# First loads by need on two queues, value buffer cleared early, epsilon inside the statistics, later norms on ScalarE, and a new order in a decoder layer

## The edit

- Loads: tiles 0 and 1 and the query/key weights are the first on SyncE's queue, tiles 2 and 3 come on ScalarE's queue behind the constants; the ALiBi table and the bit rows move back.
- The value buffer's first half is zeroed on VectorE, its second half on GpSimd; the cross-attention mask is filled by VectorE.
- Epsilon: each tile's statistics get a third group of count 0, mean 0 and 256 * epsilon, written once, so that the aggregation yields the variance plus epsilon; GpSimd's separate addition goes.
- The second and third norms are scaled on ScalarE instead of GpSimd.
- The factor of the down weights is applied as the spread scales are copied, so the rounding chain of the down weights has 10 passes instead of 11.
- The scheduler's durations, landing times, priorities and patience are new, and so is the order of all engines. The priorities (one per stage, now with a slope over the index) are left out below.

```diff
@@ loads on SyncE's queue
-            for t in range(HALF):
+            for t in range(2):
                 sp.dma_start(x_sb[:, t, :], x_tiles[t]).then_inc(x_loaded[t], 16)
-            sp.dma_start(alibi_sb[:, :], alibi).then_inc(alibi_loaded, 16)
+            sp.dma_start(w_T[:, WQ:WK + 1, :, :], W_qk_T.rearrange("m (i p) o -> p m i o", p=P)).then_inc(qk_loaded, 16)
             sp.dma_start(x_sb[:, HALF:TILES, :], x_tiles[HALF:TILES].rearrange("t p e -> p t e")).then_inc(
                 x_loaded[HALF], 16)
-            sp.dma_start(bit_rows[:, :], bits).then_inc(bits_loaded, 16)
             sp.dma_start(row_biases_all[:, :, :], row_biases.unsqueeze(0).broadcast_to([P, 2, E])).then_inc(
                 bias_loaded, 16)
             sp.dma_start(raw_T[:, :].rearrange("p (c k) -> p c k", c=FC),
                          W_up_T.rearrange("(c p) k -> p c k", p=P)).then_inc(raw_T_loaded, 16)
+            sp.dma_start(bit_rows[:, :], bits).then_inc(bits_loaded, 16)
@@ loads on ScalarE's queue
             act.dma_start(const[:, :], consts).then_inc(const_loaded, 16)
+            for t in range(2, HALF):
+                act.dma_start(x_sb[:, t, :], x_tiles[t]).then_inc(x_loaded[t], 16)
             act.dma_start(bias_cols[:, :], biases).then_inc(bias_cols_loaded, 16)
-            act.dma_start(w_T[:, WQ:WK + 1, :, :], W_qk_T.rearrange("m (i p) o -> p m i o", p=P)).then_inc(qk_loaded, 16)
             act.dma_start(w_T[:, WV:WO + 1, :, :], W_vo_T.rearrange("m (i p) o -> p m i o", p=P)).then_inc(vo_loaded, 16)
+            act.dma_start(alibi_sb[:, :], alibi).then_inc(alibi_loaded, 16)
@@ norms on GpSimd
                     pool.wait_ge(var_ready[n], t + 1)
-                    pool.tensor_scalar(var_eps[:, n, t:t + 1], mean_var[:, n, t, 1:2], LN_EPS, None,
-                                       ALU.add).then_inc(pool_step, 1)
-                    steps += 1
-                    pool.wait_ge(pool_step, steps)
-                    pool.tensor_tensor(rstd[:, n, t:t + 1], var_eps[:, n, t:t + 1], minus_half[:, :],
+                    pool.tensor_tensor(rstd[:, n, t:t + 1], mean_var[:, n, t, 1:2], minus_half[:, :],
                                        ALU.pow).then_inc(rstd_ready[n], 1)
...
-                if stage == "norm" and at[0] != LN1:
...
-                    pool.tensor_scalar(xn[:, ring[t % len(ring)], :], x_sb[:, t, :], rstd[:, n, t:t + 1],
-                                       shift[:, n, t:t + 1], ALU.mult, ALU.add).then_inc(xn_ready[n], 1)
...
-                if stage == "x_fill":
-                    pool.memset(x_mask[:, :, :], OTHER_ROW).then_inc(x_mask_filled, 1)
@@ norms and spread scales on ScalarE
+                if stage == "norm" and at[0] != LN1:
+                    n, t = at
+                    ring = XN_RING[n]
+                    act.wait_ge(shift_ready[n], t + 1)
+                    if t >= len(ring):
+
+                        act.wait_ge(xn_turned[n], t - len(ring) + 1)
+                    act.activation(xn[:, ring[t % len(ring)], :], x_sb[:, t, :], ACT.Identity,
+                                   bias=shift[:, n, t:t + 1], scale=rstd[:, n, t:t + 1]).then_inc(xn_ready[n], 1)
...
-                    act.activation(q_scale[:, i // 4, i % 4 * 512:(i % 4 + 1) * 512], bank[7][:, :],
-                                   ACT.Copy).then_inc(scale_ready, 1)
+                    spread = q_scale[:, i // 4, i % 4 * 512:(i % 4 + 1) * 512]
+                    if i < 4:
+                        act.activation(spread, bank[7][:, :], ACT.Copy).then_inc(scale_ready, 1)
+                    else:
+
+                        act.wait_ge(h_factor_ready, 1)
+                        act.activation(spread, bank[7][:, :], ACT.Copy, scale=w_factor[:, :]).then_inc(scale_ready, 1)
@@ VectorE: rounding, fills, statistics, the factor
+                    if m == DOWN:
+
+                        return dve.tensor_scalar(q_code[:, :].bitcast(U16), scale.bitcast(U16), -1.0, w_bits[:, :],
+                                                 ALU.mult, ALU.add)
...
-                if s == 9:
-                    dve.wait_ge(h_factor_ready, 1)
-                    return dve.tensor_scalar(q_code[:, :], q_x[:, :], w_factor[:, :], None, ALU.mult)
-                return dve.tensor_tensor(w_down_q[:, :, :], q_code[:, :].rearrange("p (c n) -> p c n", c=FC),
+                return dve.tensor_tensor(w_down_q[:, :, :], q_x[:, :].rearrange("p (c n) -> p c n", c=FC),
...
+                if stage == "eps_fill":
+
+                    for first, value in ((6, 0.0), (7, 0.0), (8, E * LN_EPS)):
+                        dve.memset(stats[:, :, :, first:first + 1], value).then_inc(eps_set, 1)
+                    dve.wait_ge(eps_set, 3)
+                if stage == "v2_zero" and at[0] == 0:
+                    dve.memset(v2[:, 0:B // 2, :, :, :], 0.0).then_inc(v2_zeroed[0], 1)
+                    dve.wait_ge(v2_zeroed[0], 1)
+                    for j in range(2):
+                        dve.memset(v2[j * S:(j + 1) * S, 0:B // 2, :, j, D:D + 1], 1.0).then_inc(v2_ones_set[0], 1)
+                if stage == "x_fill":
+                    dve.memset(x_mask[:, :, :], OTHER_ROW).then_inc(x_mask_filled, 1)
...
-                    step(dve.bn_stats(stats[:, n, t, :], x_sb[:, t, :]))
+                    step(dve.bn_stats(stats[:, n, t, 0:6], x_sb[:, t, :]))
                     dve.bn_aggr(mean_var[:, n, t, :], stats[:, n, t, :]).then_inc(var_ready[n], 1)
...
+                    step(dve.tensor_scalar(w_bits[:, :], w_factor[:, :].bitcast(U16)[:, 1:2], float(127 << 7), None,
+                                           ALU.add))
```

More of the change, by code:

```diff
@@ L58 @@
 BUP = 3 * EC
-QUANT_STEPS = {UP: 10, DOWN: 11}
+QUANT_STEPS = {UP: 10, DOWN: 10}
 ATTN_BANK = 4
@@ L65 @@
             (1, 0): ("pool", "pool", "pool", "act"), (1, 1): ("pool", "pool", "pool", "act")}
-K_US = {"act": 0.70, "dve": 0.53, "pool": 0.85}
+K_US = {"act": 0.71, "dve": 0.45, "pool": 0.9}
 HI_ENGINE = ["act" if i < FC else "pool" for i in range(len(BLOCKS))]
@@ L104, in layer_norm @@
         ring = XN_RING[n]
-        add("stats", (n, t), "dve", 0.64, before)
-        add("rstd", (n, t), "pool", 0.86 if n == LN1 else 1.15, [("stats", (n, t))])
+        add("stats", (n, t), "dve", 0.64, before + [("eps_fill", ())])
+        add("rstd", (n, t), "pool", 0.60 if n == LN1 else 0.98, [("stats", (n, t))] + ([("v2_zero", (1,))] if n == LN1 else []))
         reused = [("turn", (n, t - len(ring)))] if t >= len(ring) else []
@@ L110, in layer_norm @@
         else:
-            add("norm", (n, t), "pool", 0.55, [("rstd", (n, t))] + reused)
+            add("norm", (n, t), "act", 0.39, [("rstd", (n, t))] + reused)
         last = ("low", (t,)) if n == LN3 else ("turn_copy", (n, t))
@@ L119, in stages @@
         add(name, at, f"dma {name} {at}", us)
-    add("warm_fill", (), "pool", 0.4)
+    add("warm_fill", (), "pool", 0.53)
+    add("eps_fill", (), "dve", 0.3)
     for i in range(WARM):
@@ L125, in stages @@
     keys = {}
-    add("twin", (), "act", 0.4, [("load_const", ())])
+    add("twin", (), "act", 0.32, [("load_const", ())])
     add("bias_hi", (), "act", 1.1, [("load_alibi", ())])
-    add("bias_lo", (), "dve", 1.15, [("bias_hi", ())])
+    add("bias_lo", (), "dve", 1.22, [("bias_hi", ())])
     add("bo_fold", (), "pe", 0.95, [("load_vo", ()), ("load_biases", ())], [7], ("bo_sum", ()))
@@ L152, in stages @@
             add("v_odd", at, "dve", 0.69, [("v", at), ("v2_zero", (h,))])
-        add("v2_zero", (h,), "pool", 2.5)
-    add("x_fill", (), "pool", 0.96)
-    add("q_bias", (), "dve", 0.2, [("load_biases", ())])
+    add("v2_zero", (0,), "dve", 1.7, [("eps_fill", ())])
+    add("v2_zero", (1,), "pool", 2.4, [("warm_fill", ())])
+    add("x_fill", (), "dve", 0.5)
+    add("q_bias", (), "dve", 0.15, [("load_biases", ())])
     for t in range(TILES):
@@ L161, in stages @@
             left = [("q_copy", (0, c)) for c in range(EC)] + [("k_flat", (0, c)) for c in range(EC)]
-            add("s_bias", (t, r), "pe", 0.55, [("bias_lo", ()), ("twin", ())] + left, [r], ("s_sub", (EC * t + r,)))
+            add("s_bias", (t, r), "pe", 0.50, [("bias_lo", ()), ("twin", ())] + left, [r], ("s_sub", (EC * t + r,)))
         add("scores", (t,), "pe", 1.1, [("s_bias", (t, r)) for r in range(EC)] + [("q_copy", (h, c)) for c in range(EC)] +
@@ L174, in stages @@
         reused = [("attn_turn", (t - 2,))] if t >= 2 else []
-        add("pv", (u,), "pe", 0.75, [("prob_copy", (u,))] + values + reused, [4], ("normalise", (u,)))
-        add("normalise", (u,), "dve", 0.50, [("pv", (u,))])
+        add("pv", (u,), "pe", 0.70, [("prob_copy", (u,))] + values + reused, [4], ("normalise", (u,)))
+        add("normalise", (u,), "dve", 0.53, [("pv", (u,))])
     for t in range(TILES):
@@ L186, in stages @@
         add("x_exp", (t,), "act", 0.50, [("x_max", (t,))] + ([("x_prob_T", (t - 2,))] if t >= 2 else []))
-        add("x_prob_T", (t,), "pe", 0.28, [("x_exp", (t,))], [6], ("x_prob_copy", (t,)))
```

(86 more changed lines are left out.)

## The computation

```python
x = x + self_attention(layernorm(x))        # 16 heads of 16, causal, ALiBi bias, biases on q, k, v, out
x = x + cross_attention(layernorm(x), ctx)  # one head of 256, scores / 16, masked keys, no projections
x = x + ffn(layernorm(x))                   # 256 -> 1024, gelu (tanh form), -> 256

def layernorm(x): return (x - mean(x)) / sqrt(var(x) + 1e-5)
def ffn(x):       # both weights rounded to MXFP4: blocks of 32 rows share a power of two, codes 0 .. 6
    return gelu(x @ dequant(up) + up_bias) @ dequant(down) + down_bias
```

## Where the time went without the edit

| | before |
|---|---|
| time, median of 2 runs | 141.67 us (141.58 to 141.75) |
| time of the profiled execution | 141.92 us |
| its span in the trace | 139.9 us |
| busy: TensorE, VectorE, ScalarE, GpSimd | 85%, 76%, 54%, 54% |
| TensorE busy from 100 to 120 us | 15.24 of 20 us, granted clock 0.91 |
| TensorE busy from 130 to 140 us | 6.59 of 10 us, granted clock 0.95 |
| bytes moved by DMA | 10.92 MB, mean 78 GB/s; 340 to 405 GB/s from 7 to 21 us |
| landing of the query/key and the value/output weights | 7.6 and 10.2 us after issue at 1.63 and 2.12 us |

### One profiled run, no edit

One profiled execution on the slowest core, in us unless ns is written; L12 is line 12 of the kernel. 1 busy time (PEld: TensorE's weight loads), 2 busy tenths in 40 slices (PEclk: granted clock), 3 DMA queues, 4 the chain that ended last, 5 costly groups with the idle time before them and its releaser, 6 DMA issues. The chain is left out here.

```text
span 139.9 us, 3117 instructions
## 1 busy us (share of the span) xinstructions
PE 118.6 (85%) x1038; PEld 82.3 (59%) x1043; DVE 106.0 (76%) x241; ACT 75.9 (54%) x154; POOL 76.2 (54%) x132
## 2 busy tenths in 40 slices
PE   0046999999999997999999999979863987999991
PEld 0025745854476576766676777754622366798870
DVE  0577367989974798887998998968995958398752
ACT  2242148423788674666567546536991747855530
POOL 8786140209990052272767227887887008786750
PEclk9999999999999999999999999999999599999998
DMA  4899999700090000000000000000000000004022
GB/s 119 278 365 340 405 340 321 294 11 0 0 281 26 2 5 0 0 5 0 0 0 5 0 2 5 0 0 5 0 0 0 0 2 0 5 0 150 7 75 75
DMA packets 8911, 10.92 MB, mean 78 GB/s; under 512 B 1600, under 2 KB 7872, under 8 KB 8768
## 3 DMA queue, kind: packets, MB, share of 16 engines
q1 hardware_dynamic: 7552, 9.54, 20.5%
q10 hardware_dynamic: 1344, 1.19, 2.7%
HBM read 9.68 MB, written 1.05 MB: 77 GB/s over the span
## 5 line engine op out<-in xcount | busy, mean ns | idle before, releaser
L583 POOL TENSOR_SCALAR var_eps<-mean_var 128x1 f32<-128x1 f32 x24 | 9.4, 390 | 37.2 <-DVE mean_var L842 36.5
L1007 PE MATMUL bank<-const,xn 128*128 128x128 f32 x48 | 10.5, 308 | 15.0 <-DVE xn L850 9.2
L1171 PE MATMUL bank<-xn_T,w_T 128*128 128x256 f16 (+1 forms) x96 | 19.0, 328 | 0.8 <-ACT h_sb L756 0.8
L973 DVE SCALAR_TENSOR_TENSOR h_lo<-h_sb,h_factor,h_hi 128x256 f16<-128x256 f32 (+1 forms) x24 | 14.6, 616 | 6.0 <-POOL h_hi L641 4.4
L1007 PEld LDWEIGHTS bank<-const,xn 128*128 128x128 f32 x48 | 5.8, 151 | 19.8 <-issue 19.2
L756 ACT ACTIVATE h_sb<-bank,bias_cols 128x256 f32<-128x256 f32 (+1 forms) x24 | 12.9, 545 | 7.1 <-PE bank L1171 6.7
L587 POOL TENSOR_TENSOR rstd<-var_eps,minus_half 128x1 f32<-128x1 f32 x24 | 14.7, 612 | 2.0
L1188 PE MATMUL bank<-w_down_q,h_hi 128*128 128x256 bf16 x64 | 14.9, 272 | 0.2 <-DVE h_lo L973 0.2
L1188 PE MATMUL bank<-w_down_q,h_lo 128*128 128x256 bf16 x64 | 14.9, 273 | 0.0
L1029 PE MATMUL bank<-xn_T,w_T 128*128 128x512 f32 x32 | 14.7, 600 | 0.0
L841 DVE BATCH_NORM_STATS2 stats<-x_sb 128x6 f32<-128x256 f32 x24 | 10.0, 418 | 5.0 <-DMA x_sb<-in_x_dram 4.9
(11 more groups left out here) (100 smaller groups left out, 265.7 us busy)
## 6 DMA issues: line engine op xcount, KB each, us to landing
raw_T<-in_W_up_T_dram SPq DMA_DIRECT2D x1, 1024.0 KB, 10.9
raw<-in_W_up_dram SPq DMA_DIRECT2D x1, 1024.0 KB, 13.4
ctx_T<-in_ctx_by_feature_dram SPq DMA_DIRECT2D x1, 1024.0 KB, 9.6
ctx_sb<-in_ctx_dram SPq DMA_DIRECT2D x1, 1024.0 KB, 9.7
raw_T<-in_W_down_T_dram SPq DMA_DIRECT2D x1, 1024.0 KB, 6.2
raw<-in_W_down_dram SPq DMA_DIRECT2D x1, 1024.0 KB, 5.4
out_dram<-x_sb SPq DMA_DIRECT2D x8, 128.0 KB, 1.8
x_sb<-in_x_dram SPq DMA_DIRECT2D x4, 128.0 KB, 3.5
```

The costliest lines, as they stand in the source:

```text
L973: dve.scalar_tensor_tensor(out=h_lo[:, i % H_RING, 0:n], in0=h_sb[:, i % H_RING, 0:n], scalar=h_factor[:, :], in1=h_hi[:, i % H_RING, 0:n] ...
L1007: last = pe.transpose(dst[:, c * P:(c + 1) * P], xn[:, ring[t % len(ring)], c * P:(c + 1) * P], ident)
L1171: last = pe.matmul(dst[:, 0:block_columns(i)], w_up_q[:, c, f * P:(f + 1) * P], xn_T16[:, tiles[0]:tiles[-1] + 1, at16:at16 + P], start=(k ...
```

## Measured

Run time went down by 3.2%.

The kernel after takes 137.38 us (median of 11 runs, 136.25 to 139.02) against 141.95 us (10 runs, 141.15 to 144.35) of the kernel before on the same chips: a ratio of 0.968, 95% interval 0.9642 to 0.9718, some 4.5 us faster. Ratios here leave disturbed runs out, three of the six of experiment 6 among them, so they can lie off the quotient of the medians. The profiled execution took 137.02 us, with a span of 135.2 us (139.9 before).

A forecast was written before the change was run, and what follows sets the result against it. TensorE, busy 85% of the span, was taken as the bound, so its idle time counts. Gains of 2.5 (start), 2.0 and 0.4 (norms) and 0.6 (down weights) sum to 5.5 us: 136.2 us, range 132.5 to 139.8.

The forecast's parts named there:

- The total: Whole kernel: 2.5 + 2.0 + 0.4 + 0.6 = 5.5 us gained, giving 136.2 us; chance 0.76 of over 2% faster.
- The start: Kernel start, limited by transfers: reordered loads and earlier clearing bring the first projection 2.5 to 3 us earlier; -2.5 us.
- That TensorE passes a gain at the start on to the end: After the start: TensorE is nearly full for the next 35 us, so most of the start's gain should last.
- The norms: Norms and epsilon leave GpSimd, freeing 21.2 us: 2.0 us off TensorE's wait near 104 us, 0.4 us off cross-attention's end.
- The shorter chain of the down weights: Before the first down product: the folded factor takes one 0.75 us pass off the chain holding it back; -0.6 us.
- The strongest way to the other side: A norm queued on ScalarE behind a table load or gelu holds TensorE, two or three places, 3 us each: 145 us.

The follow-up runs named there:

- experiment 6: The kernel after, norms on ScalarE, in an order whose priorities the same scheduler searched anew: 137.60 us, ratio 0.959 to the kernel before.

## Review

### Why the prediction was right in its total and wrong in its working

The main cause of the gain is the new order of the engines' work, made for the new places of the operations. All new operations and loads in the order of before took 142.13 us, a ratio of 0.9991 (0.9961 to 1.0021): nothing was gained. The prediction has no term for the order; it names it only as a danger. The order in turn needs the freed GpSimd for a part of its worth. With the norms and the epsilon additions put back on GpSimd under the new order the kernel took 148.75 us; in an order searched for that, 139.77 us (0.982, 0.975 to 0.988); with the norms on ScalarE, in an order searched the same way, 137.60 us (0.959, 0.952 to 0.967). The latter two are 2.2 points apart, some 3 us by these ratios and 2.2 us by the medians; against the kernel after, the one with the norms on GpSimd is 1.4 points behind, of which 0.9 us is a later start. In the profiles the stretch from the first query or key matmul to the last down product took 120.8 us before, 120.4 us with everything new in the order of before, 118.0 us with the norms on GpSimd in their own order (its fastest run), and 117.3 us in the kernel after. So a fitting order, with the other changes, gains more than half of the 4.5 us without the move of the norms, and the place of the norms is worth 0.7 to 3 us.

- **The total.** Forecast were 136.2 us, a gain of 5.5 us, within 132.5 to 139.8 us; measured were 137.38 us and 4.5 us. The direction, the size and the range hold, the composition does not: the start gave 1.2 us where 2.5 us were forecast, the rest of the kernel 3.5 us where 3.0 us were, and neither came wholly in the way forecast. That the total is near is in part luck: the two errors offset each other.
- **The start, forecast at 2.5 us by transfers landing earlier.** This step failed. The first projection did not come 2.5 to 3 us earlier, it came 0.5 us later (12.93 against 12.40 us). The value weights, which it needs, still took 9.9 us from issue to landing (10.2 us before) and so landed at 12.6 us (12.3 before). The 7 KB of biases, now behind two tiles on the same queue, took 7.1 us instead of 3.1 us and held back the first norm, which cost little: in the searched order with the norms on ScalarE the first transpose came 2.9 us earlier, and the projection, waiting for the weights, 0.1 us earlier. What the start did give, 1.2 us, comes from warm-up matmuls, products of zeros, that the new order puts ahead of and between the first transposes: the first 32 value matmuls took 1.97 us instead of 3.68 us. Without the warm-up matmuls they took 3.47 us again, and the next projection began 0.90 us later. With the load queues of before put back it began 0.97 us later, as the value weights landed at 13.8 us; since the same queues landed them at 12.3 us in the kernel before, no worth of the new queues is shown.
- **That TensorE passes a gain at the start on to the end.** This held to a tenth of a microsecond in one and the same order: from the first query or key matmul to the last down product the kernel after, the one without the warm-up and the one with the old load queues took 117.3, 117.4 and 117.3 us, though they started that stretch at 14.83, 15.73 and 15.80 us.
- **The norms, forecast to free 21.2 us of GpSimd and to take 2.4 us off the path.** GpSimd lost 23.1 us (3.3 us of it through the fills that moved to VectorE, while the 24 roots took 2.2 us more), and the wait of 3.2 us for its norm went. The error is in the sum: it counted the end of a wait as time gained. In the order of before that wait went as well, and TensorE then waited 3.2 us for gelus of ScalarE instead (0.8 us before). In orders that fit, the move was worth 0.7 to 3 us, which holds the size forecast.
- **The shorter chain of the down weights, forecast at 0.6 us.** This step failed in its premise, that the chain holds back the first down product: in the kernel before the weights were ready at 112.28 us, and TensorE began that product at 113.92 us, 1.6 us later, without a wait for them. The weights are ready at 106.28 us in the kernel after, where the order places the passes earlier; with the shorter chain in the order of before they were ready at 112.32 us, in a kernel that started 0.9 us later.
- **The strongest way to the other side**, norms that queue on ScalarE and hold TensorE. In the kernel after no wait of TensorE for ScalarE exceeds 0.6 us. In the order of before it did happen, with waits for gelus of up to 1.7 us, 3.2 us in all, the longest behind a norm and a table load on ScalarE; the time came out at 142.13 us, not at the 145 us named. ScalarE's added load was forecast well: about 6 us, measured 6.5 us.

Three parts of this stay less certain. The 1 us each that the kernels without the warm-up and with the old load queues lost rests on one trace each; their timed intervals overlap that of the kernel after. What the new order does in the rest of the kernel is shown by the times, but not parted among its many moves. And an order searched longer for norms on GpSimd might do better than 139.77 us.

### What to carry to other kernels

Where every engine runs a fixed order, price an operation's removal or move together with the order: the same operations gave 0% in the old order and 3.2% in the new one, and the new order with the norms and the epsilon additions put back on GpSimd lost 4.4%. A wait that goes away is a gain only if the next thing in the queue is ready; look for what would end the next wait. And when small loads are moved behind large ones, follow who reads the small one first: here 7 KB held the first norm of the kernel, and it cost little only because larger weights landed later still.

### What the runs showed of the hardware

- A call of GpSimd can stretch while VectorE runs a wide pass. In the kernel before, a shift of 128x1 that took 0.27 us at 94.96 us took 1.35 us, from 104.97 to 106.32 us, while VectorE ran an addition of two SBUF tensors of 128x2048 from 105.06 to 106.27 us; with the norms on GpSimd in their own order, a norm of about 0.55 us took 2.12 us. The Trainium skill, "SBUF — State Buffer", section "Who interferes with whom", says that a VectorE instruction with two SBUF inputs contends with a GpSimd instruction that reads SBUF, the two sharing a port, and that ScalarE never waits for it. The trace agrees: the stretched shift ended 0.05 us after the pass, and in the kernel after the 16 norms on ScalarE took 0.59 to 0.60 us each, the one at 98.73 us beside a pass from 99.04 us among them. The root stays on GpSimd, and its mean rose from 612 to 706 ns.
- The first matmuls of a kernel can run at little more than half their rate while the granted clock reads 1.00. The same 32 value matmuls took 3.68 us in the kernel before, after 2.4 us of transposes and little else, 3.47 us in the kernel after without its warm-up matmuls, and 1.97 us with them, even with 2.40 us of waiting right before. The ratio, 1.87, is near that of the two clock levels, 2.4 and 1.2 GHz. The Trainium skill, "TensorE: Matmul & The Clock Gate", section "What's actually happening", says that the throttled state is the default and that activity releases it; the durations with and without warm-up agree. The warm-up is not wholly reliable: with the norms back on GpSimd and the same warm-up, the 32 matmuls took 2.96 us, in the order searched for that, the warm-up lying otherwise, 3.38 us, and in the order searched for norms on ScalarE, after 2.24 us of waiting, 2.49 us, at a granted clock of 0.77 on average over them and of 0.50, the lower level, right behind them.
- A small transfer can take twice as long behind larger ones of its queue: 7 KB took 3.1 us behind the constants alone (2.9 us with the old load queues put back), and 7.1 us with two tiles of 128 KB between (6.0 to 7.5 us in the six kernels with these queues). It was also issued 1 us later there, and the runs do not part the two.
